# A fused perceiver layer: values spread through memory, 64-row score tiles, two buffers for slot rows

### What does this kernel compute?

```python
x = x + cross_attention(layernorm(x), ctx)      # x: 64 x 32 x 256, ctx: 64 x 257 x 256, one head
x = x + self_attention(layernorm(x))            # 16 heads of 16, causal over 32 rows, rope, biases
xn = layernorm(x)                               # 2048 rows
logits = xn @ gate_W                            # 8 experts
gates = softmax(logits); tk_g, tk_i = top_k(gates, 2)
tk_g = tk_g / (sum(tk_g) + 1e-8)
out = x + xn + sum over the two chosen experts e of tk_g[e] * (relu(xn @ W1[e] + b1[e]) @ W2[e] + b2[e])
```

### Which lines change?

The values are computed with token rows on the partitions, copied by ScalarE, stored to memory on ScalarE's DMA queue, and loaded by four DMAs on SyncE's queue into two buffers of `v_heads`, cleared once at the start. The value bias is folded into the output bias row. Keys are rotated and spread over the heads by one VectorE operation per half, with four heads' masks in a 64-row half; the scores are matmuls on 64-row tiles, and the causal mask is put into PSUM by a bf16 matmul. VectorE subtracts the largest score in GpSimd's place. Logits come with token rows on the partitions, the gates are left unnormalized until the slot rows, and slot rows, slot numbers and scatter semaphores have two buffers. The order of the steps in VectorE's slot changes.

```diff
@@ SyncE @@
+            def spread_values(b):
+                if not (isinstance(b.i, int) and b.index() < 2):
+                    wait_apart(sp, s["y_ps"], b.count(2), sp_passed)
+                if isinstance(b.i, int) and b.index() == 0:
+                    sp.wait_ge(heads_ones, 1)
+                wait_apart(sp, v_stored[b.p], b.visits() * 16, sp_passed)
+                for r in range(HQ):
+                    sp.dma_start(v_heads[r * T:(r + 1) * T, b.p, :, r, 0:DH].rearrange("p b w c -> p b (w c)"),
+                                 v_kept[b.p].rearrange("(b t) (r e) -> t b r e", b=GB, r=HQ)[:, :, r]).then_inc(v_loaded[b.p], 16)
...
@@ GpSimd @@
+            nc.gpsimd.tensor_copy(ident_b[:], ident)
+            nc.gpsimd.tensor_copy(causal_b[:], causal).then_inc(masks_ready, 1)
+            nc.gpsimd.tensor_tensor(rope_heads[:], rope.unsqueeze(1).unsqueeze(1).broadcast_to([P, HQ, GB, T]),
+                                    head_mask.unsqueeze(2).unsqueeze(3).broadcast_to([P, HQ, GB, T]), ALU.mult).then_inc(rope_ready, 1)
+            nc.gpsimd.memset(v_heads[:].rearrange("p u b r w c -> p (u b r w c)"), 0.0).then_inc(heads_empty, 1)
...
             def slot(a, b, d, c, f):
-                run((key_heads, b), (lambda g: rstd_of(g, 1), f), (lambda g: rstd_of(g, 3), d), (less_largest, b), (residual3, d),
+                run((lambda g: rstd_of(g, 1), f), (lambda g: rstd_of(g, 3), d), (residual3, d),
                     (residual1, f), (lambda g: rstd_of(g, 2), a), (residual2, a), (scatter, c))
...
@@ ScalarE @@
             def values(b):
-                for k in range(DC):
-                    last = nc.scalar.activation(
-                        vT[:, k], sa[1][:, k * P:(k + 1) * P].rearrange("p (b t) -> p b t", b=GB).unsqueeze(2).broadcast_to([P, GB, HQ, T]),
-                        ACT.Identity, bias=b_cols[:, 2, k:k + 1])
-                last.then_inc(s["vT_ready"], 1)
-
-            def key_heads(b):
-                act.wait_ge(s["kT_ready"], b.count())
-                for h in range(HC // 2, HC):
-                    last = nc.scalar.activation(k_heads[:, 1, :, h * T:(h + 1) * T], kT[:, 1].rearrange("p (b k) -> p b k", b=GB),
-                                                ACT.Copy, scale=head_mask[:, h:h + 1])
+                nc.scalar.copy(v_rows[:, b.p].rearrange("p r w c -> p c r w"),
+                               sa[1][:, 0:D].rearrange("p (c r w) -> p c r w", c=NB, r=HQ)).then_inc(s["v_rows_ready"], 1)
+
+            def keep_values(b):
+                if not (isinstance(b.i, int) and b.index() < 2):
+                    act.wait_ge(v_loaded[b.p], b.visits() * (16 * HQ) - 16 * HQ)
+                act.wait_ge(s["v_rows_ready"], b.count())
+                nc.scalar.dma_start(v_kept[b.p], v_rows[:, b.p].rearrange("p r w c -> p (r w c)")).then_inc(v_stored[b.p], 16)
...
@@ VectorE @@
+            def rotated_keys(b):
+                for c in range(DC):
+                    last = nc.vector.scalar_tensor_tensor(
+                        out=k_heads[:, c], in0=sa[0][:, D + c * P:D + (c + 1) * P].unsqueeze(1).broadcast_to([P, HQ, P]),
+                        scalar=b_cols[:, 1, c:c + 1], in1=rope_heads[:].rearrange("p h b t -> p h (b t)"),
+                        op0=ALU.add, op1=ALU.mult)
...
             def slot_rows(c):
-                wait(dve, scattered, c.count(1) * (16 * TOP))
+                if not (isinstance(c.i, int) and c.index() < 2):
+                    dve.wait_ge(scattered[c.p], c.visits() * (16 * TOP) - 16 * TOP)
...
-            def value_heads(b, n):
-                dve.wait_ge(s["vrep_ps"], b.count(1) * 2 + (n + 1))
-                nc.vector.tensor_tensor(
-                    v_heads[:, 2 * n:2 * n + 2, :, :, 0:DH].rearrange("p b c h w -> p (b c) h w"),
-                    sa[1][:].rearrange("p (c h w) -> p c h w", h=HQ, w=DH),
-                    vhead_mask.unsqueeze(1).unsqueeze(3).broadcast_to([P, 2 * H // HQ, HQ, DH]), ALU.mult).then_inc(s["v_heads_ready"], 1)
...
-            def self_masked(b):
                 dve.wait_ge(s["att_ps"], b.count())
-                nc.vector.tensor_tensor(att[:], as_heads(sa[0][:], H, T), causal.unsqueeze(1).broadcast_to([P, H, T]),
-                                        ALU.add).then_inc(s["att_masked"], 1)
+                nc.vector.tensor_reduce(att_max[:].rearrange("p (a h) -> p a h", a=2), all_scores, AX.X, ALU.max).then_inc(s["att_max_ready"], 1)
+
+            def less_largest(b):
+                dve.wait_ge(s["att_max_ready"], b.count())
+                nc.vector.tensor_tensor(att_sub[:].rearrange("p (a h) k -> p a h k", a=2), all_scores,
+                                        att_max[:].rearrange("p (a h) -> p a h", a=2).unsqueeze(3).broadcast_to([P, 2, HC, T]),
+                                        ALU.subtract).then_inc(s["att_sub_ready"], 1)
...
             def slot(a, b, d, c, f):
-                run((logits_rows, c), (self_sums, d), (self_scaled, d), (logits_largest, c), (gate_sum_of, c), (gates_of, c),
-                    (largest_gates, c), (cross_largest, a), (norm1, f), (cross_bias, a), (largest_experts, c), (weights_sum, c),
-                    (chosen_rows, c), (keys_queries, b), (self_end, d), (key_heads, b), (lambda g: value_heads(g, 0), b),
+                run((self_sums, d), (self_scaled, d), (logits_largest, c), (cross_largest, a), (norm1, f), (cross_bias, a),
+                    (largest_gates, c), (largest_experts, c), (chosen_rows, c), (rotated_keys, b), (rotated_queries, b), (self_end, d),
                     (norm3, d), (cross_sum, a), (cross_mix, a), (lambda g: mean_of(g, 1), f), (lambda g: mean_of(g, 3), d),
-                    (self_masked, b), (routed_rows, c), (self_largest, b), (lambda g: value_heads(g, 1), b), (slot_rows, c),
-                    (gate_places, c), (normed3, d), (normed1, f), (cross_end, a), (norm2, a), (bias_score, f), (bias_score_end, f),
-                    (lambda g: mean_of(g, 2), a), (own_places, c), (own_slots, c), (normed2, a))
+                    (self_largest, b), (routed_rows, c), (less_largest, b), (normed3, d), (normed1, f), (gate_places, c), (cross_end, a),
+                    (norm2, a), (slot_rows, c), (bias_score, f), (bias_score_end, f), (lambda g: mean_of(g, 2), a),
+                    (own_places, c), (own_slots, c), (normed2, a))
...
-            def logits_rows(c):
                 pe.wait_ge(s["xn3T_ready"], c.count())
                 for k in range(DC):
-                    last = mm(gp[0:E, 2 * P:3 * P], gate_w[:, k], xn3T[:, k], start=(k == 0), stop=(k == DC - 1))
-                last.then_inc(s["logitsT_ps"], 1)
-
-            def logits(c):
-                wait_apart(pe, s["logitsT_ready"], c.count(), pe_passed)
-                nc.tensor.transpose(gp[:, 3 * P:3 * P + E], logitsT[:], ident[0:E, 0:E]).then_inc(s["logits_ps"], 1)
+                    last = mm(gp[:, 3 * P:3 * P + E], xn3T[:, k], gate_w[:, k], start=(k == 0), stop=(k == DC - 1))
+                last.then_inc(s["logits_ps"], 1)
...
             def self_scores(b):
-                for k in range(DC):
-                    for j in range(GB):
-                        last = mm(sa[0][T * j:T * j + T, k * HC * T:(k + 1) * HC * T], qT[:, k, T * j:T * j + T],
-                                  k_heads[:, k, j], start=True, stop=True, tile_position=(0, T * j))
+                pe.wait_ge(s["v_rows_ready"], b.count())
+                for h in range(2):
+                    mm(half_scores[h], ident_b[:], causal_b[:].unsqueeze(1).broadcast_to([P, HC, T]), start=True, stop=True)
+                for c in range(DC):
+                    for h in range(2):
+                        rows = slice(h * HALF, (h + 1) * HALF)
+                        for j in range(GB):
+                            last = mm(half_scores[h][T * j:T * j + T, c * P:(c + 1) * P], qT[rows, c, T * j:T * j + T],
+                                      k_heads[rows, c, :, T * j:T * j + T], start=False, stop=True,
+                                      tile_position=(h * HALF, T * j), skip_group_check=True)
...
             def self_mix(d):
-                pe.wait_ge(s["v_heads_ready"], d.count() * 2)
+                pe.wait_ge(v_loaded[d.p], d.visits() * (16 * HQ))
...
-                        last = mm(sa[2][T * j:T * j + T, c4 * w:(c4 + 1) * w], attT[:, c4, T * j:T * j + T],
-                                  v_heads[:, j, c4].rearrange("p h w -> p (h w)"), start=True, stop=True, tile_position=(0, T * j))
+                        last = mm(sa[2][T * j:T * j + T, c4 * w:(c4 + 1) * w], attT[:, n, T * j:T * j + T],
+                                  v_heads[:, d.p, j, :, :, c4], start=True, stop=True, tile_position=(0, T * j))
...
             def slot(a, b, d, c, f):
-                run((norm1T, a), (norm3T, c), (self_weightsT, d), (queries, a), (logits_rows, c), (self_mix, d), (norm2T, b),
```

(145 more changed lines are left out.)

47 lines of the change are left out of this document (21 added, 26 removed).

### Where does the old version spend its time?

The page is one execution under the profiler, slowest core; times in us unless marked ns, Lnnn a source line. Parts: engine busy times, 40 slices in busy tenths (PEclk is TensorE's granted clock), DMA queues, the critical chain, the costliest instruction groups (busy, mean ns, idle before and its releaser), DMA issues.

```text
span 480.2 us, 12134 instructions
## 1 busy us (share of the span) xinstructions
PE 412.6 (86%) x3793; PEld 347.0 (72%) x3793; DVE 305.7 (64%) x1093; ACT 245.0 (51%) x520; POOL 238.2 (50%) x298
## 2 busy tenths in 40 slices
PE   6788999799999899999998851499999999999960
PEld 5566877677777777777777530489999999999950
DVE  1047888788887888888887874415455555555530
ACT  1436655555566556555655330226566665666620
POOL 2023435544654464456445542326667667766631
PEclk9799999999999999999999996659999999999995
DMA  8842356236525543464252200013444445444511
GB/s 254 199 147 100 96 154 187 57 122 186 156 62 143 175 137 82 142 186 123 82 159 66 78 23 23 11 45 55 68 79 68 67 66 79 75 66 67 78 22 22
DMA packets 47440, 48.11 MB, mean 100 GB/s; under 512 B 15360, under 2 KB 35840, under 8 KB 47392
## 3 DMA queue, kind: packets, MB, share of 16 engines
q1 hardware_dynamic: 38800, 37.19, 27.2%
q0 software_dynamic: 8608, 10.53, 13.2%
HBM read 38.10 MB, written 9.77 MB: 100 GB/s over the span
## 4 chain that ended last, share of the span: by engine, by line
PE 45%; DVE 22%; DMA 16%; issue 7%; POOL 3%; SPq 3%; POOLq 0%; ACT 0%; DVEq 0%; ACTq 0%
PE xa L1245 14%; DMA slots<-slot_row,place_slot 9%; PE sa L1083 7%; PE sa L1257 7%; PE gp L1257 6%; DVE xn L725 4%; DMA out<-exp_scaled,ids 3%; DMA ctx_last<-in_ctx 3%; DVE v_heads L862 3%; DVE k_heads L840 3%; PE xa L1142 2%; PE sa L1216 2%; DVE xn_bk L737 2%; DVE slot_row L805 2%; PE sa L1029 2%
## 5 line engine op out<-in xcount | busy, mean ns | idle before, releaser
L570 POOL DMA_INDIRECT out<-exp_scaled,ids x39 | 61.7, 1583 | 51.2 <-SPq L453 21.6
L1245 PEld LDWEIGHTS xa<-ctxT,w_now 128*128 128x128 f32 x624 | 78.9, 199 | 3.7 <-issue 1.8
L1245 PE MATMUL xa<-ctxT,w_now 128*128 128x128 f32 x624 | 79.6, 283 | 1.1 <-ACT ctxT L690 1.1
L1005 DVE TENSOR_SCALAR ctxT<-xa,b_cols 128x128 f32<-128x128 f32 x156 | 44.0, 344 | 48.2 <-PE xa L1245 48.1
L593 ACT COPY ctxT<-turn 128x512 f32<-128x512 f32 x64 | 36.1, 588 | 32.6 <-PE turn L1052 32.4
L555 POOL DMA_INDIRECT ctxT<-normed_rows,ids x39 | 38.4, 984 | 17.1 <-issue 9.1
L494 POOL TENSOR_TENSOR var_eps<-mean_var,eps 128x1 f32<-128x1 f32 x48 | 9.1, 189 | 76.0 <-DVE mean_var L721 76.0
L686 ACT COPY ctx_in<-w 128x1024 f32 x39 | 40.8, 1045 | 10.6 <-issue 10.5
L680 ACT COPY w_now<-w 128x1024 f32 x39 | 40.6, 1042 | 10.8 <-DVE table L971 10.5
L1052 PE MATMUL turn<-cst,ctx_in 128*128 128x128 f32 x256 | 39.4, 291 | 3.5 <-DMA ctx_last<-in_ctx 3.5
L690 ACT COPY ctxT<-turn 128x256 f32<-128x256 f32 x39 | 14.5, 373 | 51.2 <-PE turn L1029 49.1
(11 more groups left out here) (166 smaller groups left out, 913.4 us busy)
## 6 DMA issues: line engine op xcount, KB each, us to landing
ctx_in<-in_ctx SPq DMA_DIRECT2D x16, 1024.0 KB
w<-in_W SPq DMA_DIRECT2D x16, 512.0 KB, 9.1
x_in<-in_x SPq DMA_DIRECT2D x16, 128.0 KB, 2.1
ctx_last<-in_ctx SPq DMA_DIRECT2D x16, 128.0 KB
normed_rows<-xn SPq DMA_DIRECT2D x16, 128.0 KB, 1.7
out<-x SPq DMA_DIRECT2D x16, 128.0 KB, 1.7
b_rows<-in_b SPq DMA_DIRECT2D x8, 128.0 KB
ids<-slots SPq DMA_DIRECT2D x39, 1.0 KB, 2.2
```

The costliest lines, as they stand in the source:

```text
L570: nc.gpsimd.indirect_dma_start(out=out, out_offset=bass.IndirectOffsetOnAxis(ap=ids[:, t.slot, 0:1], axis=0), in_=exp_scaled[:, t.pair], i ...
L1005: last = nc.vector.tensor_scalar(hid_relu[:, t.pair, m], xa[t.pair][:, m * P:(m + 1) * P], b1_cols[:, bass.ds(e, 1), m], 0.0, ALU.add, ALU ...
L1245: last = mm(xa[t.pair][:, m * P:(m + 1) * P], w1_now[:, t.pair, k, m * P:(m + 1) * P], xgT[:, t.pair, k], start=(k == 0), stop=(k == DC - 1))
```

### What were the times without the change?

| What | Value |
|---|---|
| median of 3 runs | 486.02 us (483.31 to 487.71) |
| profiled execution: time, span | 482.12 us, 480.2 us |
| 0 to 32 us: PE, DVE, ACT, POOL busy | 22.59, 7.13, 9.95, 6.89 us |
| 100 to 260 us (slots in steady state) | 148.69, 136.53, 93.25, 84.35 us |
| 260 to 330 us (drain, tables, first experts) | 44.93, 38.10, 21.15, 26.41 us |
| 330 to 480 us (experts) | 133.67, 71.27, 82.92, 91.75 us |
| chain of waits, whole span | PE 45%, DVE 22%, DMA 16%, issue 7% |

### Did it help?

Change in run time: +1.1%.

The changed kernel takes 492.77 us (median of 20 runs, 486.73 to 502.0), the kernel before 484.9 us (20 runs). The ratio is 1.0111, 95% interval 1.0082 to 1.0139: about 1% slower, some 5 us. It leaves out slow runs, those over 1.5% above the fastest of their kernel: nine of the twenty with the change, whose other eleven have a median of 490.32 us.

The account below looks back on a forecast made before the run. The prediction took the chain through TensorE and VectorE, TensorE first, to bound a slot. From 486.0 us it took 16 for the slots and 7 for the drain, and added 1 for start-up: 464 us, range 450 to 477.

Parts of the forecast that it names:

- What bounds a slot: Pipelined slots: no single engine bounds one; the chain alternating between TensorE and VectorE does, TensorE first, 16.1 us per slot.
- the 1.1 us per slot: Pipelined slots: removed TensorE, VectorE and ScalarE work was to take 1.1 us off each of some 15, 16 us.
- the drain: After the pipelined slots: two buffers take scatter waits of 4.52 and 5.47 us off the chain, counted as 7 us.
- The store and the four loads: Pipelined slots: transfers of the values through memory, listed as added work, with no cost of their own in the sum.
- way to slower: Slots: values' store and load, behind a context load, land too late for the mixing; 2.5 us each, 502 us; slower 0.06.
- The start-up: Before VectorE's first norm: GpSimd's clearing and table building hides under the first context load or costs about 1 us.
- The strided read of the values: Mixing in the pipelined slots: listed as added work, with no size of its own in the sum.

### Why was the prediction wrong?

**The main cause.** The change was forecast to gain 22 us (464 us, between 450 and 477) and lost about 5 us of 485 (ratio 1.0111). The main cause is a wait on SyncE, worth 21 to 26 us. SyncE runs its steps in a fixed order, and the change puts a wait for the landing of the value store at the head of its slot, in front of the next context load. The store, 128 KB on ScalarE's queue, completes late in four slots, because the slot rows' scatter on GpSimd's queue is still open: in one slot it was issued at 84.75 us and landed at 92.37 us, 0.7 us after the scatter's last completion, while the DMA engines had stood idle since 87 us. The context load then left SyncE 5.4 us later than in an undisturbed slot and took 3.9 us longer to land, TensorE turned the context at 108.31 us, and the slot took 26.1 us in place of 14.9 us. With the value loads pointed at an input, all transfers kept and every wait for the store gone, the kernel took 461.95 us (0.9575 of before, 0.9487 to 0.9662), 26 us less than with the change by the two ratios. With the wait on SyncE kept and the mixing freed of every wait for values, it took 491.69 us (1.0132). With SyncE freed and the mixing made to wait for the store, it took 465.62 us (0.9672), still 21 us less than with the change.

**What bounds a slot, and the 1.1 us per slot: right.** The prediction said that the chain through TensorE and VectorE bounds a slot, TensorE first, and took 1.1 us off each of 15 slots. Undisturbed slots, those with no late context load, went from 16.1 to 14.9 us. TensorE's busy time in a slot fell only from 15.1 to 14.6 us; the rest is idle time of TensorE that closed, while VectorE's busy time fell from some 13.8 to 11.1 us. Now TensorE alone bounds a slot, busy 98% of it. With the wait for the store out of SyncE's way the whole kernel came to 461.95 us, near the 464 us forecast, but in part by luck: between the profiles of before and of that run the slots gained 19.8 us (16 forecast), the drain 3.1 us (7 forecast), and the first `x1` came 3.3 us later (1 forecast).

**The store and the four loads: the step that failed.** The sum named them as added and gave them no cost, neither for the store's landing nor for a wait on SyncE. The prediction's way to slower was close, in that it named the trip of the values through memory, but it put the trip behind the context load and its cost on the mixing, which would want the values before they had landed. The order on SyncE is the other way round: the context load stands behind the trip. That rival's 502 us is near by accident: it put 2.5 us on each of 15 slots, while four slots lost 5.0 to 11.2 us. The mixing's own wait was worth little (461.95 against 465.62 us when the mixing waited for the store alone, with overlapping intervals). What the trace of before could have shown is the scatter: its chain of waits holds one of 10.46 us in the steady slots, and its expert loads take 9.1 us to land (start, us, what):

```profile
145.19 10.46 DMA slots<-slot_row,place_slot
```

A store issued among them need not land in the 1.7 us of the stores of normalized rows, which in the kernel before are issued after they have ended. When the scatter was left out, the value store did land in 1.7 us, no slot was longer than 15.0 us with SyncE's wait in place, and the kernel took 454.69 us.

**The drain: right in kind, about twice too large.** The prediction took 7 us of the two scatter waits of 4.52 and 5.47 us off the chain. Two buffers for slot rows alone, in the kernel before, gained 5.0 us (2.6 to 7.5). In the profiles the drain fell by 3.5 us, and steady slots that had been held too (17.5, 16.6 and 16.8 us down to about 16.1 us) by 2.4 us; the start-up and the expert stage differ by some 3 us, one up and one down. A piece of the chain is not what its removal gains. In the drain of the kernel before VectorE stood idle for the scatter only 0.95 and 3.27 us (of 7.3 us in all), while the chain's pieces count from the scatter's issue, when VectorE still had other work:

```profile
290.34 0.23 DVE L805 TENSOR_SCALAR slot_row<-top_gates,top_sum 128x2 f32<-128x2 f32 x1 [0.95 <-DMA slots<-slot_row,place_slot]
299.66 0.23 DVE L805 TENSOR_SCALAR slot_row<-top_gates,top_sum 128x2 f32<-128x2 f32 x1 [3.27 <-DMA slots<-slot_row,place_slot]
```

In the changed kernel a part is given back (36.0 us from the last `x1` to the first load of slot numbers, 37.7 us before), since in the drain the trip of the values (store 4.03 us, SyncE's issues, load 1.76 us) is on the chain.

**The start-up: nothing to see.** One us was added for GpSimd's clearing. The first `x1`, the first output of cross-attention, starts at 31.4 us after the change and at 28.1 us before, but at 31.5 us also in the kernel before with two buffers for slot rows alone, which clears nothing; the granted clock over the first 32 us was 0.73, 0.89 and 0.84 in these three. So the difference can't be put down to the change.

**The strided read of the values: real, and within the gain.** One matmul record of the mixing went from 223 to 303 ns (medians). It stands inside the 14.9 us of an undisturbed slot, which is shorter than before all the same.

**The clock follows the loss.** In the long slot TensorE was busy for 1.76 of the 5 us from 92 to 97 us, and the granted clock over the slot was 0.80, between full speed and the half of it (2.4 and 1.2 GHz); the cross-attention mixing took 1.94 us in place of 1.07 us. With SyncE's wait gone the clock stayed at 1.00 from 100 to 240 us. The Trainium skill, "TensorE: Matmul & The Clock Gate", section "HAM oscillation — how this bites in real kernels", describes idle gaps that cost clock as well as their own length; the trace agrees with its 0.80.

**What stays open.** What of the scatter holds the other completions (the 8-byte rows, their number, or GpSimd's queue) was not separated; its packets, like the store's, had ended more than 6 us before its last completion. Why a context load issued behind a scatter takes 9.4 to 11.6 us, against 7.3 to 7.8 us, is open too. An order of SyncE with the context load ahead of the wait, or value loads on another queue, was not tried.

### What carries over to other kernels?

Before a wait is put into a queue of DMA issues, list what stands behind it in that engine's program: here a transfer off the path became critical because a critical load was issued after the wait for it. Take a store's landing from one issued at the same place in the slot, among the same scatters and loads, not from one issued when nothing else is open (1.7 against up to 8.2 us here for the same 128 KB). And when busy time falls and the span does not, list the slots one by one: a mean of 17.3 us hid slots of 14.9 and of 26.1 us.

### What did the hardware show that was not expected?

A store of 128 KB whose packets were done 1.4 us after its issue completed 6.3 us later than that, with the DMA engines at a share of 0.01 from 87 to 92 us, because a scatter of 8-byte rows on another queue was open; without the scatter the same store landed in 1.7 us. The expert's weights, 512 KB, were held the same way: 13.3 us to land with the scatter, 7.6 us without it, with their packets done by 85.0 us and their last completion at 90.53 us. The scatter itself, two times 128 rows of 8 bytes, took some 8 to 13 us from its first issue to its last completion in the slots shown.
